# A mixture-of-experts vision block on one core: the combination of a group moves from the first pair of experts to the middle of the second

## The chip, the core and the metric

The kernel runs on one core of one Trainium2 chip, as one launch. Time is device time of that core in microseconds. The kernel before takes 308.21 us in the median of three runs (308.18 to 309.59). Every row of a profile below comes from one profiled execution, whose own time is 309.0 us.

## The reference: what is computed

Eight images of 3 x 128 x 128 become 8 x 64 = 512 tokens of 192 numbers. A self-attention block and a soft mixture of experts follow; nearly all the time goes to the mixture:

```python
xn = _l2norm(x, axis=2)                                   # x: (8, 64, 192)
logits = jnp.einsum('bld,des->bles', xn, phin)            # 32 experts, 32 slots each
d_w = jax.nn.softmax(logits, axis=-1)
c_w = jax.nn.softmax(logits.reshape(b, l, E * S), axis=-1)
slots = jnp.einsum('bld,bles->besd', xn, d_w)
h = jax.nn.gelu(jnp.einsum('besd,edh->besh', slots, w1) + b1[:, None, :], approximate=False)
eo = jnp.einsum('besh,ehd->besd', h, w2) + b2[:, None, :]
return jnp.einsum('bkd,blk->bld', eo.reshape(b, E * S, d), c_w)   # the combination
```

Each expert has a first layer of 192 x 768 and a second of 768 x 192, over 256 rows (32 slots of 8 images). All values are float32.

## The kernel before

**Groups and halves.** The 32 experts go in 8 groups of 4 (`EG`, `NG`), and a group in two halves of a pair of experts: `u = 0` has experts 4j and 4j+1, `u = 1` has 4j+2 and 4j+3. The function `groups` writes group 0 out with `first`, runs the middle ones in a loop, and writes group 7 out with `last`; for TensorE group 1 is written out too. Each engine has its own `body(j, first, last)`, whose order is written by hand. Semaphores tie the engines together, and each engine takes its instructions in the order written.

**Precision.** TensorE works with operands split into a high part (rounded) and a low part (the rest). ScalarE makes the high parts (`w1_split` L390, `w2_split` L396), VectorE the low parts (L567, L573). Every product of the first layer is three matmuls, and the second layer has a matmul of 384 columns (L1064) and one of 192 (L1065) per block, whose two halves are summed afterwards: ScalarE copies the low half (`low_copy` L520) and VectorE adds (`add_low` L776, instruction L784) into `eot`.

**TensorE's order in a half.** `f1_pair` (L989) is the first layer of both experts: `full_rows(0)` (128 contraction rows, 18 matmuls, L1003), `half_rows(0)` and `half_rows(1)` (the other 64 rows, two tiles at a time in the two halves of the array, 36 matmuls, L1019), `full_rows(1)` (18 matmuls). Then come the second layers, `f2` (L1052), four blocks of 12 matmuls: expert a rows 0 and 1, expert a+1 rows 0 and 1. The fourth block of the first half waits for the first `add_low` of its pair, because it uses that bank again (L1058, L1059). Between them, in the first half:
- `combine(j - 1, False)` (L1068) right after `f1_pair`, in groups 1 to 6: 8 products of 128 contraction rows by 64 columns, one for each image, 16 instructions at L1080. They multiply the transposed weights `cwT` by the outputs `eog` of group j-1 and add into the two banks `Y`. It waits for `cwT` and for the landing of all eight output transfers of group j-1 (`eo_in`).
- `weight_transposes(j)` (L1095) after the second block of `f2`: four transposes of the group's combination weights `cws` (made by GpSimd, L310) into bank `G` = 3 of PSUM (L1100). ScalarE copies the bank to `cwT` (L545) after all of `low_copy(0, 1)`.

In the second half, between the second and third block of `f2`, `slots(j + 1)` (L952) makes the inputs of the next group's experts, 32 instructions at L962, into banks 0, 1, 2 and 5. ScalarE makes their high parts (`slots_hi` L421), VectorE their low parts (`slots_lo` L600, instruction L604), and the next group's `f1_pair` waits for the last of these (L1033). The second half's `f1_pair` waits for the copy of `cwT` (L1035), since it uses bank 3 itself.

Groups 6 and 7 are combined after the loop (L1129 to L1131). In group 7 the first half has four more transposes (`sum_transposes` L1087), and VectorE has the sums of the weights there (`totals` L748).

**SyncE's order.** All transfers are issued by SyncE. Per expert i of a group: `for r in range(2)` the output transfer from `eot` to `eog` (L264), each after its `add_low`, the first of the group also after the combination of the group before (L262); then the loads of weights of the expert four further on (`load` L190), after the splits and the GELU that read that buffer. `eot` has four buffers, two per expert of a pair, so `add_low` of the second half waits for the landing of the outputs of the first half (L781), and that of the next first half for those of the second half (L783).

**GpSimd's order.** Per group: `weights(cws, j, ...)` after the transposes of the group before (L353), then the weights `dwn` of the next group's slots.

Of the kernel before, what the change touches and what calls it, by code (L numbers as in the profile page):

```python
# [14 lines left out]
ACT = mybir.ActivationFunctionType  # L15
# [10 lines left out]
EG = 4  # L26
NG = E // EG
# [22 lines left out]
def vit_block(nc, xT, wtokT, wattnA, wattnC, phi, b2, wts, out):  # L50
# [3 lines left out]
    with ctx:  # L54
# [22 lines left out]
        cwT = sb("cwT", [P, NT * P])  # L77
# [52 lines left out]
        eog_last, cwT_last = phT, xT2[:, 0, :]  # L130
# [4 lines left out]
        R = ctx.enter_context(nc.psum_tensor("R", [P, 6, 512], F32))  # L135
        EO = R[:, 4:6, :]
        Y = ctx.enter_context(nc.psum_tensor("Y", [P, 2, 512], F32))
        G = 3
        SLOT_BANKS = (0, 1, 2, 5)


# [24 lines left out]
        w1_hi, w1_lo, w2_hi, w2_lo = (sem(n) for n in ("w1_hi", "w1_lo", "w2_hi", "w2_lo"))  # L166
# [9 lines left out]
        def wait(eng, s, value):  # L176

            if not isinstance(value, int) or value > 0:
                eng.wait_ge(s, value)
# [10 lines left out]
        def load(slot, e):  # L190

            nc.sync.dma_start(raw[:, slot, 0:W1], wts[bass.ds(e, 1), :, 0:W1]).then_inc(w1_in[slot], 16)
            nc.sync.dma_start(raw[:, slot, W1:], wts[bass.ds(e, 1), :, W1:]).then_inc(w2_in[slot], 16)
# [42 lines left out]
        @block.sync  # L236
        def _(sp):
            def tokens_in(t):
                sp.dma_start(xTs[:, t, :, :], xT[t]).then_inc(tok_in[t], 16)

            sp.dma_start(eog[:, 0:PK + 1, :], wtokT).then_inc(wtok_in, 16)
            tokens_in(0)
            tokens_in(1)
            for part, done in ((slice(0, VC), attn_in), (slice(VC, None), vo_in)):
                sp.dma_start(wat[:, part], wattnA[:, part]).then_inc(done, 16)
                sp.dma_start(watC[:, part], wattnC[:, part]).then_inc(done, 16)
            tokens_in(2)
            sp.dma_start(phi_in_rows[:, :], phi).then_inc(phi_in, 16)
            tokens_in(3)
            for e in range(EG):  # L250
                load(e, e)
            sp.dma_start(b2s[:, :], b2).then_inc(b2_in, 16)

            def body(j, first, last):
                for i in range(EG):
                    e = j * EG + i
                    for r in range(2):


                        sp.wait_ge(eo_add, e * 2 + (r + 1))  # L260
                        if i == 0 and r == 0 and not last:
                            wait(sp, comb, j)  # L262
                        at = S * i + SB * r
                        sp.dma_start((eog_last if last else eog)[at:at + SB, :, :], eot[:, 2 * (i % 2) + r, :]).then_inc(eo_in[i], 16)  # L264
                    if not last:

                        sp.wait_ge(w1_lo, e + 1)
                        sp.wait_ge(w2_lo, e + 1)

                        sp.wait_ge(gelu_bank, e * 3 + 3)  # L270
                        load(i, e + EG)

            groups(sp, body)
            for n, t in enumerate((slice(0, 2), slice(2, 3), slice(3, 4))):
                sp.wait_ge(fin_up, t.stop)
                sp.dma_start(out_v[:, t, :], xn[:, t, :]).then_inc(out_done, 16)
            sp.wait_ge(out_done, 48)
# [89 lines left out]
        def _(act):  # L367
# [146 lines left out]
            def body(j, first, last):  # L514
                for u in range(2):
                    a, i = j * EG + 2 * u, 2 * u
                    more = not (last and u == 1)
                    grp, nxt = j + u, (2 * u + 2) % EG

                    def low_copy(second, r):  # L520

                        e = a + second
                        act.wait_ge(f2_bank, e * 2 + (r + 1))
                        wait(act, eo_add, e * 2 + (r - 1))
                        nc.scalar.activation(eol[:, r, :], f2_bank_of(u, second, r)[:, D:2 * D],  # L525
                                             ACT.Copy).then_inc(eo_cp, 1)

                    gelu(a, 0, i, j)
                    gelu(a + 1, 1, i + 1, j)
                    if more:  # L530
                        w1_split(a + 2, 0, nxt, grp)
                    low_copy(0, 0)
                    if more:
                        w1_split(a + 3, 1, nxt + 1, grp)
                    low_copy(0, 1)
                    if u == 1 and not last:
                        slots_hi(j + 1)
                    if last and u == 0:
                        act.wait_ge(gT_mm, 1)
                        nc.scalar.activation(gateT[:, :], R[0:3 * E, 4, :], ACT.Copy).then_inc(gT_up, 1)  # L540
                    if u == 0:
                        act.wait_ge(cwT_mm, j + 1)
                        if not last:
                            wait(act, comb, j)
                        nc.scalar.activation(cwT_last if last else cwT[:, :], R[:, G, :], ACT.Copy).then_inc(cwT_up, 1)  # L545
                    if more:
                        w2_split(a + 2, 0, nxt, grp)
                    low_copy(1, 0)
                    low_copy(1, 1)
                    if more:  # L550
                        w2_split(a + 3, 1, nxt + 1, grp)
# [271 lines left out]
        def _(pe):  # L823
# [128 lines left out]
            def slots(jj):  # L952

                pe.wait_ge(gelu_bank, jj * 12)
                for part in range(2):
                    cols = slice(P * part, P * part + P)
                    for t in range(NT):
                        if part == 0:
                            pe.wait_ge(dwn_up, jj * NT + (t + 1))
                        for par in range(2):  # L960
                            rows = slice(L * par, L * par + L)
                            x = mm(R[:, SLOT_BANKS[2 * part + par], GC * t:GC * t + GC], xnp[rows, t, cols],  # L962
                                   dwn[rows, t, :], start=True, stop=True)
                            if t == NT - 1:
                                x.then_inc(sl_mm, 1)
# [20 lines left out]
                  (slots_first, (40.1, 40.6, 41.1, 41.6,)), (phi_T, (20.2, 24.8,)),  # L986
                  (logits, (29.0, 30.4, 32.0, 33.5, 34.7, 36.2, 37.5, 38.9,)), (keep_busy, (42.4,)))

            def f1_pair(a, j, u):  # L989

                c_products = ((w1h, xCh), (w1h, xCl), (w1l, xCh))
                a_products = ((w1h, xABh), (w1h, xABl), (w1l, xABh))
# [4 lines left out]
                def full_rows(second):  # L997

                    slot = 2 * u + second
                    for t in range(HT):  # L1000
                        c = slice(P * t, P * t + P)
                        for p, (w, x) in enumerate(a_products):
                            y = mm(tile_of(second, t), w[:, second, c], x[:, slot, :],  # L1003
                                   start=(not second and p == 0 and t % 2 == 0), stop=(second == 1 and p == 2),
                                   skip_group_check=True)
                        if second and t % 2:
                            y.then_inc(f1_bank, 1)
# [19 lines left out]
                first = isinstance(a, int) and a == 0  # L1027
# [3 lines left out]
                    pe.wait_ge(far_cp, 2 * NT - 1)  # L1031
                if u == 0:
                    pe.wait_ge(sl_lo, 2 if first else j * 4 + 4 + MORE)  # L1033
                else:
                    pe.wait_ge(cwT_up, j + 1)  # L1035
                    if isinstance(j, int) and j == NG - 1:
                        pe.wait_ge(gT_up, 1)
                full_rows(0)
                if first:
                    pe.wait_ge(sl_lo, 4)  # L1040
# [6 lines left out]
                half_rows(1)  # L1047
                if first:
                    pe.wait_ge(sl_lo, 4 + MORE)
                full_rows(1)  # L1050

            def f2(e, u, second, r):  # L1052
# [42 lines left out]
            def weight_transposes(j):  # L1095

                pe.wait_ge(cws_up, j + 1)
                pe.wait_ge(gelu_bank, j * 12 + 4)
                for t in range(NT):
                    x = nc.tensor.transpose(R[:, G, P * t:P * t + P], cws[:, t, :], ident[:, :])  # L1100
                x.then_inc(cwT_mm, 1)
# [9 lines left out]
            def body(j, first, last):  # L1111
                for u in range(2):
                    a = j * EG + 2 * u
                    f1_pair(a, j, u)
                    if u == 0 and not (first or last):
                        combine(j - 1, False)
                    f2(a, u, 0, 0)
                    f2(a, u, 0, 1)
                    if u == 0:
                        weight_transposes(j)  # L1120
                    if u == 1 and not last:
                        slots(j + 1)
                    f2(a + 1, u, 1, 0)
                    if u == 0 and last:
                        sum_transposes()
                    f2(a + 1, u, 1, 1)
# [53 lines left out]
```

## Time and profile before

| what | value |
|---|---|
| median of 3 runs | 308.21 us (308.18 to 309.59) |
| the profiled execution, its own time | 309.0 us |
| its span, first to last instruction | 307.2 us |
| TensorE, matmuls: busy | 297.9 us, 97% of the span |
| VectorE: busy | 247.2 us, 80% |
| ScalarE: busy | 223.1 us, 73% |
| GpSimd: busy | 63.8 us, 21% |
| DMA queue of SyncE: share of 16 engines' span | 49.2% |
| chain that ended last | 75% TensorE, 9% VectorE, 7% ScalarE, 5% DMA |

The 1.8 us between the profiled execution's time and its span lie before the first and after the last instruction. Group 0 begins at about 48 us and the second layer of the last expert ends at about 298.7 us; a steady group takes 31.6 us. The start of an instruction is a record; the ends of matmuls are modelled and overlap the next ones, so the spacing of starts tells what a matmul costs, and its duration does not. "issue" in a wait means that nothing in the profile shows what the engine waited for.

### The profile page before, as it was taken

What the parts mean: (1) busy time and instruction counts of PE and PEld (TensorE: products, weight loads), DVE (VectorE), ACT (ScalarE), POOL (GpSimd) and SP (SyncE); (2) the same over time, 40 slices, a digit from 0 to 9 for tenths busy, and PEclk for the clock granted to TensorE, in tenths of its full rate; (3) what the DMA queues carried; (4) which work ended last, traced back from release to release, by engine and by line L of the source; (5) the groups of instructions that cost most, each with busy time, mean ns of one, the idle gap of its engine ahead of it and who ended that gap; (6) DMA issues with size and microseconds to landing.
All of it is one profiled execution on the core that took longest, in us unless ns stands there. A gap on an engine that the chain in (4) does not pass through costs nothing.

```text
span 307.2 us, 7610 instructions
## 1 busy us (share of the span) xinstructions
PE 297.9 (97%) x2604; PEld 280.6 (91%) x2604; DVE 247.2 (80%) x437; ACT 223.1 (73%) x486; POOL 63.8 (21%) x111
## 2 busy tenths in 40 slices
PE   8999999999999997999999999999999999998995
PEld 8998778999999996999999999998999899998993
DVE  0568998989787977799888978897889787979751
ACT  1468699879686966596959786887678767877730
POOL 1284567060005000240015000600060006000000
PEclk9999999999999999999999999999999999999999
DMA  7991000083919284655556473737282819190112
GB/s 258 390 411 47 0 2 0 15 274 106 309 36 289 74 208 142 197 167 186 173 157 202 143 216 116 244 98 261 66 293 50 309 37 316 41 320 9 51 37 66
DMA packets 20430, 48.50 MB, mean 158 GB/s; under 512 B 2266, under 2 KB 11452, under 8 KB 20412
## 3 DMA queue, kind: packets, MB, share of 16 engines
q1 hardware_dynamic: 20412, 48.26, 49.2%
q8 instruction: 11, 0.18, 0.2%
q14 instruction: 7, 0.06, 0.1%
HBM read 41.56 MB, written 0.39 MB: 137 GB/s over the span
## 4 chain that ended last, share of the span: by engine, by line
PE 75%; DVE 9%; ACT 7%; DMA 5%; issue 3%; SPq 0%; DVEq 0%; ACTq 0%
PE R L1064 23%; PE R L1003 19%; PE R L1065 10%; PE R L1019 10%; PE R L962 4%; PE Y L1080 3%; PE R L854 3%; ACT hf L412 2%; DMA eog<-eot 2%; DMA pe_exp<-xT_dram 2%; DVE hl L588 1%; DVE mE L677 1%; PE R L1100 1%; DMA phi_in_rows<-eot 1%; DVE pe_exp L685 1%
## 5 line engine op out<-in xcount | busy, mean ns | idle before, releaser
L1064 PE MATMUL R<-w2s,hh 128*128 128x384 f32 x384 | 113.6, 364 | 1.3 <-DVE eot L784 0.8
L1065 PE MATMUL R<-w2s,hl 128*128 128x192 f32 x384 | 96.2, 250 | 0.0
L412 ACT ACTIVATE hf<-R,raw 128x256 f32<-128x256 f32 x192 | 74.0, 505 | 26.3 <-PE R L1019 26.3
L1064 PEld LDWEIGHTS R<-w2s,hh 128*128 128x128 f32 x384 | 72.1, 188 | 4.6 <-issue 1.8
L1065 PEld LDWEIGHTS R<-w2s,hl 128*128 128x128 f32 x384 | 73.3, 191 | 0.0
L588 DVE TENSOR_TENSOR hl<-hf,hh 128x512 fp32r<-128x512 f32 x96 | 65.9, 714 | 2.5
L1003 PE MATMUL R<-xABh,w1h 128*128 128x256 f32 x192 | 56.6, 295 | 0.1
L310 POOL TENSOR_TENSOR dwn<-pe_exp,rE 128x128 f32 (+1 forms) x32 | 18.7, 609 | 174.4 <-DVE rE L711 172.9
L1003 PE MATMUL R<-xABl,w1h 128*128 128x256 f32 x192 | 54.2, 282 | 0.0
L1003 PE MATMUL R<-xABh,w1l 128*128 128x256 f32 x192 | 54.1, 282 | 0.0
L585 DVE CAST hh<-hf 128x512 fp32r<-128x512 f32 x64 | 28.6, 447 | 21.4 <-ACT hf L412 20.8
L525 ACT ACTIVATE eol<-R 128x192 f32<-128x192 f32 x64 | 23.0, 359 | 28.6 <-PE R L1065 27.9
L575 DVE TENSOR_TENSOR w2s<-raw,w2s 128x1152 fp32r<-128x1152 f32 x30 | 40.2, 1339 | 4.4 <-ACT w2s L399 4.2
L570 DVE TENSOR_TENSOR w1l<-raw,w1h 128x1152 fp32r<-128x1152 f32 x30 | 40.5, 1350 | 1.7 <-ACT w1h L394 1.7
L394 ACT ACTIVATE w1h<-raw 128x1152 fp32r<-128x1152 f32 x32 | 39.3, 1227 | 0.0
L1003 PEld LDWEIGHTS R<-xABh,w1h 128*128 128x128 f32 x192 | 36.5, 190 | 2.7 <-issue 0.3
L399 ACT ACTIVATE w2s<-raw 128x1152 fp32r<-128x1152 f32 x32 | 37.5, 1171 | 0.0
L1003 PEld LDWEIGHTS R<-xABl,w1h 128*128 128x128 f32 x192 | 36.6, 191 | 0.0
L1003 PEld LDWEIGHTS R<-xABh,w1l 128*128 128x128 f32 x192 | 36.6, 191 | 0.0
L1019 PE MATMUL R<-xCh,w1h 64*128 64x256 f32 x192 | 28.9, 297 | 0.5 <-issue 0.5
L784 DVE TENSOR_TENSOR eot<-R,eol 128x192 f32<-128x192 f32 x64 | 21.7, 350 | 7.6 <-ACT eol L525 7.6
L1019 PE MATMUL R<-xCl,w1h 64*128 64x256 f32 x192 | 27.2, 279 | 0.0
(187 smaller groups left out, 437.4 us busy)
## 6 DMA issues: line engine op xcount, KB each, us to landing
raw<-wts_dram SPq DMA_DIRECT2D x32, 579.0 KB, 6.0
raw<-wts_dram SPq DMA_DIRECT2D x32, 576.0 KB, 4.1
eog<-eot SPq DMA_DIRECT2D x56, 96.0 KB, 3.0
pe_exp<-xT_dram SPq DMA_DIRECT2D x4, 384.0 KB, 5.8
phi_in_rows<-phi_dram SPq DMA_DIRECT2D x1, 768.5 KB, 7.2
phi_in_rows<-eot SPq DMA_DIRECT2D x8, 96.0 KB, 2.8
eog<-wtokT_dram SPq DMA_DIRECT2D x1, 672.0 KB, 4.5
wat<-wattnA_dram SPq DMA_DIRECT2D x1, 193.0 KB
```

The costliest lines, as they stand in the source:

```text
L394: nc.scalar.activation(w1h[:, par, :], raw[:, slot, 0:W1], ACT.Copy).then_inc(w1_hi, 1)
L399: nc.scalar.activation(w2s[:, par, :, 0:D], raw[:, slot, W1:W1 + W2].rearrange("p (t d) -> p t d", t=HT), ACT.Copy).then_inc(w2_hi, 1)
L412: g = nc.scalar.activation(hf[:, at:at + ROWS], f1_bank_of(slot // 2, par, k)[:, m * ROWS:(m + 1) * ROWS], ACT.Gelu, bias=raw[:, slot, W1 ...
L525: nc.scalar.activation(eol[:, r, :], f2_bank_of(u, second, r)[:, D:2 * D], ACT.Copy).then_inc(eo_cp, 1)
L570: nc.vector.tensor_tensor(w1l[:, par, :], raw[:, slot, 0:W1], w1h[:, par, :].bitcast(F32), ALU.subtract).then_inc(w1_lo, 1)
L575: nc.vector.tensor_tensor(w2s[:, par, :, D:2 * D], raw[:, slot, W1:W1 + W2].rearrange("p (t d) -> p t d", t=HT), w2s[:, par, :, 0:D].bitca ...
L585: nc.vector.tensor_copy(hh[:, par, 2 * k:2 * k + 2, :], hidden(par, k)).then_inc(h_hi, 1)
L588: nc.vector.tensor_tensor(hl[:, par, 2 * k:2 * k + 2, :], hidden(par, k), hh[:, par, 2 * k:2 * k + 2, :].bitcast(F32), ALU.subtract).then_ ...
L1003: y = mm(tile_of(second, t), w[:, second, c], x[:, slot, :], start=(not second and p == 0 and t % 2 == 0), stop=(second == 1 and p == 2), ...
L1019: y = mm(tile_of(second, t), w[rows, second, c], x[rows, slot, :], start=(second == 1 and p == 0 and t in BANK_FIRST), stop=(second == 0 a ...
L1064: mm(bank[:, 0:2 * D], hh[:, par, t, rows], w2s[:, par, t, :], start=(t == 0), stop=False)
L1065: x = mm(bank[:, 0:D], hl[:, par, t, rows], w2s[:, par, t, 0:D], start=False, stop=(t == HT - 1))
```

## The change

- `combine(j - 1, False)` leaves the place after the first half's `f1_pair`. It is now inside the second half's `f1_pair`, between `half_rows(1)` and `full_rows(1)`, again in groups 1 to 6.
- `weight_transposes(j)` goes from the first half (after the second block of `f2`) to the second half (between the first and the second block of `f2`), writes bank 5 in place of bank 3, and waits for the GELU that read bank 5 of the third expert.
- ScalarE's copy of `cwT` goes to the second half, between the first `low_copy` and the split of w1 that followed it.
- The second half's `f1_pair` no longer waits for the copy of `cwT`; `slots` does, since it writes bank 5. In the last group `f1_pair` still waits for `gateT`.
- On SyncE each group goes by pairs: first the loads that follow both experts of the pair, then the four output transfers of the pair.

```diff
-        G = 3
+        G = 5
...
             def body(j, first, last):
-                for i in range(EG):
+                def outputs(i):
                     e = j * EG + i
                     for r in range(2):
                         sp.wait_ge(eo_add, e * 2 + (r + 1))
                         if i == 0 and r == 0 and not last:
                             wait(sp, comb, j)
                         at = S * i + SB * r
                         sp.dma_start((eog_last if last else eog)[at:at + SB, :, :], eot[:, 2 * (i % 2) + r, :]).then_inc(eo_in[i], 16)
+
+                def next_weights(i):
+                    e = j * EG + i
+                    sp.wait_ge(w1_lo, e + 1)
+                    sp.wait_ge(w2_lo, e + 1)
+
+                    sp.wait_ge(gelu_bank, e * 3 + 3)
+                    load(i, e + EG)
+
+                for pair in ((0, 1), (2, 3)):
                     if not last:
-                        sp.wait_ge(w1_lo, e + 1)
-                        sp.wait_ge(w2_lo, e + 1)
-
-                        sp.wait_ge(gelu_bank, e * 3 + 3)
-                        load(i, e + EG)
+                        for i in pair:
+                            next_weights(i)
+                    for i in pair:
+                        outputs(i)
...
                     low_copy(0, 0)
+                    if u == 1:
+                        act.wait_ge(cwT_mm, j + 1)
+                        if not last:
+                            wait(act, comb, j)
+                        nc.scalar.activation(cwT_last if last else cwT[:, :], R[:, G, :], ACT.Copy).then_inc(cwT_up, 1)
                     if more:
                         w1_split(a + 3, 1, nxt + 1, grp)
                     low_copy(0, 1)
...
-                    if u == 0:
-                        act.wait_ge(cwT_mm, j + 1)
-                        if not last:
-                            wait(act, comb, j)
-                        nc.scalar.activation(cwT_last if last else cwT[:, :], R[:, G, :], ACT.Copy).then_inc(cwT_up, 1)
...
             def slots(jj):
                 pe.wait_ge(gelu_bank, jj * 12)
+                pe.wait_ge(cwT_up, jj)
...
-            def f1_pair(a, j, u):
+            def f1_pair(a, j, u, first_group, last_group):
...
                 if u == 0:
                     pe.wait_ge(sl_lo, 2 if first else j * 4 + 4 + MORE)
-                else:
-                    pe.wait_ge(cwT_up, j + 1)
-                    if isinstance(j, int) and j == NG - 1:
-                        pe.wait_ge(gT_up, 1)
+                elif last_group:
+                    pe.wait_ge(gT_up, 1)
...
                 half_rows(1)
                 if first:
                     pe.wait_ge(sl_lo, 4 + MORE)
+                if u == 1 and not (first_group or last_group):
+                    combine(j - 1, False)
                 full_rows(1)
...
             def weight_transposes(j):
                 pe.wait_ge(cws_up, j + 1)
-                pe.wait_ge(gelu_bank, j * 12 + 4)
+                pe.wait_ge(gelu_bank, j * 12 + 9)
...
-                    f1_pair(a, j, u)
-                    if u == 0 and not (first or last):
-                        combine(j - 1, False)
+                    f1_pair(a, j, u, first, last)
                     f2(a, u, 0, 0)
+                    if u == 1:
+                        weight_transposes(j)
                     f2(a, u, 0, 1)
-                    if u == 0:
-                        weight_transposes(j)
                     if u == 1 and not last:
                         slots(j + 1)
```

## Rows read from the trace of the kernel before

**Rows 1.** One steady group by halves: busy us and number of instructions, clock, DMA share, GB/s

```profile
142.54:158.31 15.77, 15.77 (x142) 14.98 (x141) 13.15 (x20) 11.66 (x23) 0.00 (x0) 1.00 0.54 175
158.31:174.13 15.82, 15.82 (x154) 15.23 (x153) 13.95 (x24) 12.90 (x26) 5.03 (x8) 1.00 0.58 175
```

**Rows 2.** Waits of TensorE over the whole span: total us, times, longest us

```profile
PE Y L1080 <- DMA eog<-eot: 1.9, 1, 1.9
```

**Rows 3.** Timeline of TensorE, third group: start us, us, engine, line

```profile
117.94 1.52 PE L1080 MATMUL Y<-eog,cwT 128*64 128x192 f32 x16 [1.90 <-DMA eog<-eot]
```

**Rows 4.** Timeline of TensorE at changes between full, half and combining products

```profile
149.32 0.28 PE L1003 MATMUL R<-xABh,w1l 128*128 128x256 f32 x1
...
151.26 0.25 PE L1065 MATMUL R<-w2s,hl 128*128 128x192 f32 x1
...
162.71 0.28 PE L1019 MATMUL R<-xCh,w1l 64*128 64x256 f32 x2
162.91 0.39 PE L1003 MATMUL R<-xABh,w1h 128*128 128x256 f32 x1
163.14 0.28 PE L1003 MATMUL R<-xABl,w1h 128*128 128x256 f32 x1
...
165.04 0.28 PE L1003 MATMUL R<-xABh,w1l 128*128 128x256 f32 x1
...
165.34 0.25 PE L1065 MATMUL R<-w2s,hl 128*128 128x192 f32 x1
```

**Rows 5.** Timeline of TensorE: weight transposes, and the slots of the next group

```profile
154.48 0.60 PE L1100 MATMUL R<-ident,cws 128*128 128x128 f32 x4
154.84 0.42 PE L1064 MATMUL R<-w2s,hh 128*128 128x384 f32 x1
...
168.65 2.06 PE L962 MATMUL R<-dwn,xnp 64*128 64x128 f32 x32
```

**Rows 6.** Timeline of VectorE and TensorE before the first products of a group

```profile
172.77 1.28 DVE L604 TENSOR_TENSOR xCl<-R,xCh 128x512 fp32r<-128x512 f32 x2
...
174.13 0.35 PE L1003 MATMUL R<-xABh,w1h 128*128 128x256 f32 x1
...
77.07 0.25 PE L1065 MATMUL R<-w2s,hl 128*128 128x192 f32 x1
77.38 0.36 PE L1003 MATMUL R<-xABh,w1h 128*128 128x256 f32 x1
```

**Rows 7.** Timeline of VectorE: first output sum in the first half

```profile
153.91 0.35 DVE L784 TENSOR_TENSOR eot<-R,eol 128x192 f32<-128x192 f32 x1
```

**Rows 8.** Timeline of ScalarE and VectorE in both halves

```profile
155.12 0.60 ACT L545 ACTIVATE cwT<-R 128x512 f32<-128x512 f32 x1
...
164.27 2.33 ACT L412 ACTIVATE hf<-R,raw 128x256 f32<-128x256 f32 x6
...
167.98 0.41 ACT L525 ACTIVATE eol<-R 128x192 f32<-128x192 f32 x1
...
167.30 1.29 DVE L588 TENSOR_TENSOR hl<-hf,hh 128x512 fp32r<-128x512 f32 x2
```

**Rows 9.** The output transfers of line 264: issue on SyncE in ns, and their landing

```profile
L264 SPq DMA_DIRECT2D eog<-eot x56: 547/553/673, 59.2 to 271.1; - x56
...
DMA to landing us min/median/max: 2.7/2.9/6.7
```

**Rows 10.** Timeline of GpSimd and VectorE while both run

```profile
162.70 2.73 POOL L310 TENSOR_TENSOR cws<-pe_exp,tE 128x128 f32 x4
...
164.44 1.54 DVE L588 TENSOR_TENSOR hl<-hf,hh 128x512 fp32r<-128x512 f32 x2
```

**Rows 11.** Timeline of VectorE and TensorE in the last group

```profile
282.40 0.35 DVE L784 TENSOR_TENSOR eot<-R,eol 128x192 f32<-128x192 f32 x1
...
294.76 0.25 PE L1065 MATMUL R<-w2s,hl 128*128 128x192 f32 x1
295.18 0.41 PE L1064 MATMUL R<-w2s,hh 128*128 128x384 f32 x1 [0.17 <-issue]
```

## The prediction

> **What bounds the kernel now.** I looked first at the busy time of the engines in the two halves of one steady group, a half being the pair of experts 4j, 4j+1 (u = 0) or 4j+2, 4j+3 (u = 1). TensorE is busy for 15.77 of 15.77 us and 15.82 of 15.82 us, with a granted clock of 1.00, its level of 2.4 GHz; VectorE has 13.15 and 13.95 us of work, ScalarE 11.66 and 12.90 [rows 1]. So TensorE sets the pace, and a change can help only where its stream has a hole or a product that starts later than it must. The view of waits gives one big hole in the loop: 1.9 us, once, on the transfer of an expert's outputs into eog [rows 2]. The timeline puts it in the third group, ahead of the combination of the second [rows 3]. Then I read TensorE's timeline start by start for delays that count as busy time [rows 4 to 6], and last the queues of VectorE, ScalarE and SyncE, which say what happens when work of TensorE moves from one half to the other [rows 7 to 11].
>
> **Part 1: the wait of the combination.** Combining group j-1 needs the landing of all its outputs, those of its last expert too. In the kernel before it stands behind the first pair's first layer, about 7 us after the half begins. A landing takes 2.9 us in the median and 6.7 us at most [rows 9]; the 6.7 us one fits the hole of 1.90 us [rows 3]. After the change the combination stands some 11 us later (13.8 us of first half plus 4.6 us into the second, less 7). Even a landing of 6.7 us is then past, so the hole goes: **-1.90 us**. Bounds: 0, if it isn't in most runs, and 1.90.
>
> **Part 2: changes of product shape.** Products of the first layer follow each other every 0.12 us (16 steps from 163.14 to 165.04). From the last half-row product to the second full one it takes 0.43 us, 162.71 to 163.14, where two steps are 0.24: a crossing costs 0.19 us [rows 4]. From the last full product over the combination to the second product of the second layer it takes 1.94 us (149.32 to 151.26); without a combination the same two lie 0.30 us apart (165.04 to 165.34). So it costs 1.64 us where it is, its two crossings among them, and between the same neighbours it would be worth 1.26 us of products if each crossing costs 0.19. Put between half rows and full rows it finds a crossing that is paid already, and adds one: 1.26 + 0.19 = 1.45 us. That saves 0.19 us for each of the six combinations in the loop: **-1.14 us**. I can't see a crossing from half rows to 64-column products in this trace. The bounds: it costs another 0.19 and nothing is saved, or it is free and 0.38 is saved; so 0 to 2.28 us. I take the middle, since full-to-half and half-to-full are the nearest rows. The Trainium skill (TensorEngine Tiling (Array Packing), section Key Properties) says that changing the tiling mode drains TensorE; by that rule the count of changes, three before and two after, would give the same saving, and the trace's 0.19 us is its price.
>
> **Part 3: the weight transposes.** Four of them take 154.48 to 154.84, 0.36 us [rows 5]. They go from the first half to the second between the same kind of neighbours: 0 per group. In the last group it isn't quite so. In its first half TensorE waits for an output sum that VectorE ends at 282.75, however early TensorE arrives, so taking the transposes away gains nothing; in its second half they add 0.36, and fill a hole (294.76 to 295.18 is 0.42 where 0.09 is usual) of 0.33 [rows 11]. **+0.03 us**.
>
> **Part 4: the start of a group.** The first layer of the next group waits for the four low parts of its slots. The last of them ends at 172.77 + 1.28 = 174.05 and TensorE starts at 174.13; in the first group 0.31 us lie between the last product and that start, where 0.09 is usual [rows 6]. VectorE's queue sets this. In the new second half TensorE is later there by the combination and the transposes, 1.45 + 0.36 = 1.81 us, while VectorE is later by less: the second expert's GELU began at 164.27 [rows 8]; now its first bank is done 0.12 x 5 + 0.10 + 0.28 us after full rows that start 1.45 us later than 162.91, at 165.35, so it starts 1.1 us later, and all that follows on VectorE no more than that. So 0.7 us of slack come where none is. That gives 0.22 us in the first group and, by the 0.08 us between 174.05 and 174.13, perhaps 0.04 in six others: **-0.45 us** (bounds 0 and 0.7).
>
> **Part 5: the waits that are new, and the queues.** All these I cost at nothing, with this cover.
> - First half: 1.64 and 0.36 us of TensorE's work leave it, and 13.77 us remain against VectorE's 13.15. The fourth product block of the second layer begins at 154.84 + 1.74 = 156.58, so at 154.58 afterwards, and waits for the first output sum, which VectorE ends at 154.26 [rows 5, 7]. Cover 0.32 us; beyond it every tenth is paid six times.
> - The slots now wait for cwT's copy, since bank 5 holds it. ScalarE frees itself at 167.98 + 0.41 = 168.39; 1.1 us later is 169.5; the copy of 0.60 us ends at 170.1 [rows 8]. Slots began at 168.65 and now begin at 170.46 [rows 5]. Cover 0.36 us. Behind the copy on ScalarE stand the next split of w1 and the second low copy, whose readers on VectorE have the 0.7 us of part 4.
> - SyncE holds the outputs of the first pair until the combination ends, some 6.1 us into the second half (162.91 - 158.31 + 1.45). Each issue takes 0.55 us and the landing 2.9 [rows 9], so the first expert's two have landed at 6.1 + 0.55 + 0.55 + 2.9, less than 10.2 us. The first sum of the second half, which writes over that source, stands on VectorE behind low parts that ended at 167.30 + 1.29 = 168.59 and now end near 169.7, 11.4 us into the half, and behind a split of w1 besides [rows 8]. Cover over 1.2 us. Queued behind SyncE's wait are the loads for the second pair only; the four load transfers of the first pair have gone out some 8 us before, and all loads come earlier than now.
> - The outputs of the second pair are issued behind two loads. Their next readers are ten microseconds away: nothing.
> - GpSimd's next weights wait for the transposes, so its 2.73 us of work slide from one half into the other.
>
> **Sum**: -1.90 - 1.14 + 0.03 - 0.45 = -3.46 us. The profiled execution took 309.0 us (span 307.2), so it would give 305.5. The median of the runs, 308.21, lies 0.8 us below that execution. What hangs on one landing is likely to vary, and if the 0.8 is a shorter hole in those runs, they gain 2.7 and end at 305.5; if it is not, they end at 304.75. I forecast between the two, **305.2 us**.
>
> **Rivals.**
> - **The first half becomes VectorE's.** For: cover of 0.32 us only, and 13.15 us of work in 13.77. Against: none of VectorE's inputs there gets later, some get earlier. If 0.3 us more are lost per group, 6 x 0.3 = 1.8: 307.0 us. Chance 0.12.
> - **Only the hole counts, and it is small.** The crossings don't fall, and the usual run has a hole of 1.1 us: 308.2 - 1.1 - 0.45 = 306.7 us. Against: the two crossings of the same size in rows 4. Chance 0.11.
> - **Slower: the new order of SyncE makes the outputs land late.** The sum of the second half waits on the landing of the transfers that the combination held back; behind it on VectorE stand the low parts of the slots, and behind these TensorE. It decides from a landing of 2.9 + 1.2 + 0.7 = 4.8 us on, and each group then loses what is above it. At 8 us that is 3.2 x 6 = 19 us less the 3.4 gained: 324 us; break-even is 5.4 us. For: 6.7 us have been seen once [rows 9]. Against: when these go out, the loads of the first pair are long in. Chance 0.04.
> - **Slower: GpSimd blocks VectorE where VectorE now counts.** Its 2.73 us now lie over the splits of w1 and the slots, where 0.7 us are spare. In the kernel before they lie over low parts of the hidden values: two took 1.54 us beside GpSimd and 1.29 alone [rows 8, 10], so some 0.25 to 0.5 us per 2.73, which the 0.7 covers. If VectorE stood still for all of it, seven groups would lose 2.0 us each: 308.2 - 3.4 + 14 = 319 us. By the Trainium skill (SBUF — State Buffer, section SBUF: two separate sides) the port pair that GpSimd shares with a VectorE operation of two SBUF inputs is an exclusive lock and the later of the two fully blocks; by that rule this rival would hold. The trace doesn't show a block of that size. Chance 0.03.
> - **The change doesn't do what it says**: TensorE stops at the new place because the combination's waits stand between two blocks that had none. All that it waits for is then over 10 us old; within 0.5 us of 308.2. Chance 0.03.
>
> **How the numbers follow.** The forecast has the remaining 0.67. Its own bounds are 308.2 - 1.9 - 2.28 - 0.7 = 303.3 with every saving at its highest, and about 306.2 with the crossings at half and the hole at 1.1. The range takes in the first rival: 303.8 to 307.0; what is left out is the slow rivals and the tails, under 2 in 10. A measurement of this kernel can tell about 0.5%, 1.5 us, from no change, so faster is below 306.7. The forecast is faster nearly always (0.66), the first two rivals half the time (0.11): 0.77. Slower takes the two rivals of 0.07, and the rest is 0.16.
>
> **What would show it.** Right: no wait of the combination for eog; each combination starts between half rows and full rows and takes about 1.45 us from the start of one to the start of the other; a group lasts 31.3 to 31.4 us, its halves 13.7 to 13.8 and 17.6; the start of a group follows the last product by 0.09. Wrong: TensorE waiting for the first output sum in the first half, or for cwT before the slots (the first rival); VectorE idle ahead of an output sum of the second half with an eog transfer as the cause (the third); low parts of the slots or splits of w1 of over 1.6 us beside GpSimd (the fourth); a combination that takes 1.64 us in its new place (the second).

## The result and the profile after

| | before | changed |
|---|---|---|
| median | 308.19 us (308.14 to 309.59, 4 runs) | 305.53 us (305.18 to 305.59, 4 runs) |
| ratio, 95% interval | 1 | 0.9909 (0.9889 to 0.9928) |
| profiled execution, its time and span | 309.0, 307.2 us | 305.52, 303.7 us |
| TensorE busy | 297.9 us | 295.3 us |
| GpSimd busy | 63.8 us | 74.8 us |
| a steady group | 31.59 us | 31.35 us |

The forecast was 305.2 us (303.8 to 307.0), with a chance of 0.77 for faster. In a later set of runs the changed kernel took 305.36 us against 307.96 (e11 below).

The view of busy time in one steady group by halves, after the change (from, to; sum; busy us and count of TensorE, its weight loads, VectorE, ScalarE, GpSimd; clock; DMA share; GB/s). It answers to [rows 1]:

```profile
140.12:153.78 13.66, 13.66 (x123) 13.39 (x121) 11.37 (x19) 10.73 (x22) 0.00 (x0) 1.00 0.56 193
153.78:171.47 17.69, 17.69 (x174) 16.75 (x173) 15.83 (x25) 13.51 (x27) 6.55 (x8) 1.00 0.49 164
```

TensorE still has no hole, but the halves are 13.66 and 17.69 us in place of 15.77 and 15.82: 2.11 us left the first, 1.87 came to the second, and 0.24 us are gone. The forecast was 13.7 to 13.8 and 17.6.

The waits of TensorE, longest first, against [rows 2]:

```profile
PE R L1071 <- DVE eot L790: 1.2, 1, 1.2
PE R L835 <- POOL mhalf L289: 1.1, 1, 1.1
PE R L860 <- DMA pe_exp<-xT_dram: 0.8, 1, 0.8
```

The combination (now L1087) isn't among them. The longest landing of an output transfer was 6.9 us in this execution, more than the 6.7 us that made the hole of [rows 3], and nothing waited for it. That is no test of the new place: this transfer was one of a third expert, issued at 136.94 and in at 143.83, and in its old place, after the full product at 146.85, the combination would not have waited either.

```profile
DMA to landing us min/median/max: 2.7/3.2/6.9
```

TensorE's timeline around the combination in its new place, against [rows 4]:

```profile
158.17 0.28 PE L1026 MATMUL R<-xCh,w1l 64*128 64x256 f32 x2
158.38 1.52 PE L1087 MATMUL Y<-eog,cwT 128*64 128x192 f32 x16
159.83 0.39 PE L1010 MATMUL R<-xABh,w1h 128*128 128x256 f32 x1
160.05 0.28 PE L1010 MATMUL R<-xABl,w1h 128*128 128x256 f32 x1
```

From the last half-row product to the second full one are 1.88 us (158.17 to 160.05). Without a combination they were 0.43, so it adds 1.45 us there; in its old place it added 1.64.

**Where the 3.45 us of span went.** From the start of the half rows of one group's first pair to the next group's, less the same before: group 0 -0.13; group 1 -0.23; group 2 -2.19, the hole of 1.96 and 0.23 more; groups 3 to 6 -0.24, -0.23, -0.23 and -0.30; in group 7, up to its last second layer, +0.02. Ahead of the first group +0.09, after the last second layer nothing.

**The covers that part 5 of the prediction named.** Timelines of VectorE, TensorE and ScalarE in that group, against [rows 5 to 8]:

```profile
151.44 0.35 DVE L790 TENSOR_TENSOR eot<-R,eol 128x192 f32<-128x192 f32 x1
...
152.07 0.36 PE L1071 MATMUL R<-w2s,hh 128*128 128x384 f32 x1
...
164.80 0.62 ACT L543 ACTIVATE cwT<-R 128x512 f32<-128x512 f32 x1
...
165.99 0.38 PE L969 MATMUL R<-dwn,xnp 64*128 64x128 f32 x2
...
169.38 1.27 DVE L610 TENSOR_TENSOR xCl<-R,xCh 128x512 fp32r<-128x512 f32 x2
...
171.47 0.30 PE L1010 MATMUL R<-xABh,w1h 128*128 128x256 f32 x1
```

Read in pairs: the first output sum ends at 151.79 and the fourth block starts at 152.07, 0.28 us of cover (0.32 forecast; 2.35 before). The copy of cwT ends at 165.42 and the slots start at 165.99, 0.57 us (0.36 forecast). The low parts of the slots end at 170.65 and the next group starts at 171.47, 0.82 us (0.7 forecast; 0.08 before).

### The profile page after: what moved, and what is told of

Its sections match the earlier page's. It is cut to its first block, busy times and chain, and to the rows that moved or that the text cites. A ratio compares the mean times of both kernels' runs of the same rounds, so it can differ in the third digit from the quotient of the medians.

```text
span 303.7 us, 7603 instructions
## 1 busy us (share of the span) xinstructions
PE 295.3 (97%) x2604; PEld 279.1 (92%) x2604; DVE 247.7 (82%) x437; ACT 221.3 (73%) x486; POOL 74.8 (25%) x111
## 4 chain that ended last, share of the span: by engine, by line
PE 83%; DVE 7%; ACT 6%; DMA 2%; issue 1%; SPq 0%; DVEq 0%; ACTq 0%
PE R L1071 24%; PE R L1010 22%; PE R L1026 11%; PE R L1072 11%; PE R L969 5%; PE Y L1087 4%; PE R L860 3%; DMA pe_exp<-xT_dram 2%; ACT hf L418 1%; PE R L1107 1%; DVE mE L683 1%; DVE hl L594 1%; DVE pe_exp L691 1%; ACT w2s L405 1%; ACT pe_exp L502 1%
## 5 line engine op out<-in xcount | busy, mean ns | idle before, releaser
L594 DVE TENSOR_TENSOR hl<-hf,hh 128x512 fp32r<-128x512 f32 x96 | 64.3, 698 | 3.3
L316 POOL TENSOR_TENSOR dwn<-pe_exp,rE 128x128 f32 (+1 forms) x32 | 20.0, 649 | 127.0 <-DVE rE L717 125.4
L576 DVE TENSOR_TENSOR w1l<-raw,w1h 128x1152 fp32r<-128x1152 f32 x30 | 41.9, 1396 | 0.0
L316 POOL TENSOR_TENSOR cws<-pe_exp,tE 128x128 f32 (+1 forms) x32 | 30.1, 968 | 38.8 <-PE R L1107 38.8
L531 ACT ACTIVATE eol<-R 128x192 f32<-128x192 f32 x64 | 23.7, 370 | 20.8 <-PE R L1072 20.8
L405 ACT ACTIVATE w2s<-raw 128x1152 fp32r<-128x1152 f32 x32 | 38.2, 1193 | 0.0
```

What stands on the lines that cost most here:

```text
L316: return nc.gpsimd.tensor_tensor(dst[:, t, :].rearrange("p (e s) -> p e s", s=S), pe_exp[:, t, bass.ds(j * GC, GC)].rearrange("p (e s) -> ...
L405: nc.scalar.activation(w2s[:, par, :, 0:D], raw[:, slot, W1:W1 + W2].rearrange("p (t d) -> p t d", t=HT), ACT.Copy).then_inc(w2_hi, 1)
L576: nc.vector.tensor_tensor(w1l[:, par, :], raw[:, slot, 0:W1], w1h[:, par, :].bitcast(F32), ALU.subtract).then_inc(w1_lo, 1)
L594: nc.vector.tensor_tensor(hl[:, par, 2 * k:2 * k + 2, :], hidden(par, k), hh[:, par, 2 * k:2 * k + 2, :].bitcast(F32), ALU.subtract).then_ ...
```

## The experiments

Twelve runs, in three sets (e1 to e4, e5 to e8, e9 to e12), each on a chip of its own; a set shares its runs of the kernel before. Diffs are against the changed kernel unless said otherwise.

**e1: the kernel before, profiled again.**

> The kernel before, unchanged, profiled once more. Theory: the hole ahead of the third group's combination (1.90 us in the first profile, execution 309.0) depends on one landing, and an execution that takes 308.2 us has a hole of about 1.1 us; time less hole is the same in both, 307.1 us to 0.2 us. Rival: the hole is 1.9 us again in an execution of 308.2 us, and the 0.8 us lie elsewhere (ahead of the first group, or around the span).

It took 308.28 us. The timeline ahead of the third group's combination, in the first profile (the start of the hole of [rows 3]) and then in this one:

```profile
115.77 0.28 PE L1003 MATMUL R<-xABh,w1l 128*128 128x256 f32 x1
```

```profile
115.90 0.28 PE L1003 MATMUL R<-xABh,w1l 128*128 128x256 f32 x1
117.17 0.38 PE L1080 MATMUL Y<-eog,cwT 128*64 128x192 f32 x2 [0.99 <-DMA eog<-eot]
```

From start to start 1.27 us where 0.21 is usual: the hole costs 1.06 us here, and 1.96 by the same reading in the first profile (it ran from 115.77 to 117.94, 2.17 us). Time less hole is 307.2 and 307.0 us. The theory holds: the hole varies, and its 0.90 us of difference is more than the 0.7 us between these two executions.

**e2: only SyncE's order, in the kernel before.** The diff is the SyncE part of the change alone.

> The kernel before with only SyncE's new order: loads of a pair's successors first, then the pair's outputs. Theory: the hole goes, because the loads are out of the way when the last expert's outputs are issued; 307.1 us, ratio 0.9965, TensorE's group time 31.59 us as before, and no wait of the combination for eog. Rival (the place of the combination alone removes the hole): outputs of the second pair are now issued behind two loads, 2.3 MB, their landing grows to 5 us and more and the hole appears in every group: 309 to 313 us.

307.11 us (306.62 to 307.47, 10 runs) against 307.92, ratio 0.9971 (0.9959 to 0.9983). Landings of the outputs, and a steady group of it:

```profile
DMA to landing us min/median/max: 2.7/2.9/4.6
```

```profile
140.24:171.84 31.60, 31.60 (x295) 30.22 (x293) 27.11 (x43) 24.57 (x49) 5.03 (x8) 1.00 0.50 175
```

The longest landing falls from 6.7 to 4.6 us, no hole is left, and the group stays at 31.60 us. So the order of SyncE removes the hole with the combination where it was, and that is all it brings: 0.8 us in the median (0.5 to 1.3 by the interval), the size of the hole in the usual run by this pair of medians. The rival is out.

**e3: the changed kernel with SyncE's old order.**

```diff
-                for pair in ((0, 1), (2, 3)):
-                    if not last:
-                        for i in pair:
-                            next_weights(i)
-                    for i in pair:
-                        outputs(i)
+                for i in range(EG):
+                    outputs(i)
+                    if not last:
+                        next_weights(i)
```

> The changed kernel with SyncE's old order (outputs and loads of each expert in turn). The first expert's outputs, and behind them its load, are then held until the combination in the second half. Theory: no gain is lost as long as the loads land in time: 305.5 us, landing of outputs longer (4 to 6 us) because the held loads go out between them. Rival: the outputs of the first pair land too late behind the loads for the first sums of the second half, VectorE waits for them, and behind it the slots' low parts: 0.5 to 2 us per group, 308.5 to 317 us.

334.88 us, ratio 1.0863 (1.082 to 1.0906): far beyond both. Its longest waits outside GpSimd, the two longest of TensorE, and SyncE's and ScalarE's timelines in the second half of one group:

```profile
DVE w1l L570 <- ACT w1h L394: 30.1, 12, 3.3
ACT hf L412 <- PE R L1020: 29.8, 15, 3.3
ACT w1h L394 <- DMA raw<-wts_dram: 29.4, 12, 3.1
...
PE R L1065 <- DVE eot L784: 10.0, 6, 1.8
PE R L963 <- ACT cwT L537: 7.9, 5, 1.7
```

```profile
134.00 1.22 SPq L264 DMA_DIRECT2D eog<-eot  x2
135.67 0.34 SPq L192 DMA_DIRECT2D raw<-wts_dram  x1
136.19 0.34 SPq L193 DMA_DIRECT2D raw<-wts_dram  x1
136.65 1.25 SPq L264 DMA_DIRECT2D eog<-eot  x2
138.33 0.34 SPq L192 DMA_DIRECT2D raw<-wts_dram  x1
```

```profile
139.40 1.17 ACT L394 ACTIVATE w1h<-raw 128x1152 fp32r<-128x1152 f32 x1 [1.72 <-DMA raw<-wts_dram]
...
144.34 1.17 ACT L394 ACTIVATE w1h<-raw 128x1152 fp32r<-128x1152 f32 x1 [3.07 <-DMA raw<-wts_dram]
```

The combination ends at 133.8 in this group. SyncE had stood still for it, and with it the load of w1 behind the first outputs, issued at 135.67. ScalarE wanted that buffer 2 us later and waited 1.72 us, and 3.07 us for the next one; VectorE waits behind ScalarE, TensorE behind both. I had expected the outputs' landing to be what hurts. It was the weights: my list of what is queued behind SyncE's wait held for the new order, and for the old one I hadn't drawn it up. So the new order is no extra of this change, it is what the move stands on, and it is worth 29 us here.

This run also says something of the new place. The last output of group 1 was issued at 115.36 us and landed at 121.56. The first half's last full product starts at 120.86, so in its old place the combination would have started at 121.07 and waited 0.5 us. It started at 132.39, and TensorE has no wait for eog in this run.

**e4: the combination back in its old place.**

```diff
-                if u == 1 and not (first_group or last_group):
-                    combine(j - 1, False)
                 full_rows(1)
...
                     f1_pair(a, j, u, first, last)
+                    if u == 0 and not (first or last):
+                        combine(j - 1, False)
```

> The changed kernel with the combination back in its old place, after the first half's first layer; transposes and SyncE's order stay changed. Theory: each of six combinations costs one more crossing between product shapes, 0.19 us, so +1.1 us; the start of a group still has its slack; if no hole comes back 306.7 us, with a hole of 1 to 2 us 307.7 to 308.7 us. Rival (the crossing is free and only the hole counted): 305.5 us without a hole.

306.81 us (306.39 to 307.19, 9 runs), ratio 0.9961 (0.9945 to 0.9977), no hole. One of its groups:

```profile
109.07:140.65 31.58, 31.58 (x294) 30.20 (x293) 27.41 (x43) 24.45 (x49) 6.58 (x8) 1.00 0.51 176
```

The forecast of 306.7 is met, and the rival is out. Of the 0.23 us that this group has above 31.35 us, the crossing is 0.19; the other 0.04 stand in the 12 products ahead of the slots (1.90 us from start to start for 1.86).

**e5: the combination one block later.** `combine` stands after `full_rows(1)` in place of before it.

> The changed kernel with the combination one block later: after the second half's full rows, ahead of the second layer, and no longer between half rows and full rows. Theory: one more crossing for each of six combinations and nothing else, so +1.1 us, 306.6 us on a chip where the changed kernel takes 305.5; group time 31.55 us in place of 31.36, no new wait. Rival (the crossing costs nothing of its own): 305.5 us and 31.36 us per group.

306.42 us (306.23 to 306.95, 5 runs), ratio 0.9948 (0.9934 to 0.9961). A group, and a wait that is new:

```profile
122.22:153.76 31.54, 31.54 (x294) 30.20 (x293) 27.15 (x43) 24.45 (x49) 4.25 (x8) 1.00 0.54 175
```

```profile
DVE eot L790 <- DMA eog<-eot: 6.2, 6, 1.0
```

31.54 us for 31.35, the 0.19 us of a crossing again, in the other half. A block of 2.26 us now lies on the other side of the combination, and TensorE's time changes by nothing but that. The expectation said "no new wait", and there is one: VectorE waits 1.0 us for the landing of the outputs in each of six groups. The outputs are held back 2.35 us longer, and VectorE comes to its sum 1.3 us earlier, since the full rows no longer stand behind the combination. So the landing's cover in the changed kernel is 2.35 + 1.3 - 1.0, about 2.6 us, against "over 1.2 us" in the prediction; read there directly, the first expert's outputs have landed at 163.82 and the sum starts at 166.39. This wait costs TensorE nothing: the low parts of the slots still end ahead of the next group.

**e6: SyncE's old order for the second pair only.**

```diff
-                for pair in ((0, 1), (2, 3)):
-                    if not last:
-                        for i in pair:
-                            next_weights(i)
-                    for i in pair:
-                        outputs(i)
+                if not last:
+                    for i in (0, 1):
+                        next_weights(i)
+                for i in (0, 1):
+                    outputs(i)
+                for i in (2, 3):
+                    outputs(i)
+                    if not last:
+                        next_weights(i)
```

> The changed kernel with SyncE's old order for the second pair alone (outputs of expert 2, its load, outputs of expert 3, its load), which is where the late landing of the kernel before came from; the first pair's loads still go ahead. Theory: with the combination in its new place the order of the second pair doesn't matter, since its outputs have 20 us to land: 305.5 us, no wait for eog, the longest landing 6 us or so. Rival: the later loads of the second pair reach the splits of w1 too late or push the first pair's outputs: more than 1 us above the changed kernel, with ScalarE waiting for raw.

306.16 us (305.63 to 306.36, 4 runs), ratio 0.9937 (0.9922 to 0.9953), with no wait for eog or raw and groups of 31.36 us, as in the changed kernel. So only the first pair's loads had to move. In the profiled execution, 305.63 us, nothing is lost; the other three took 306.1 to 306.4 us, and no trace shows why. The longest landing was 4.8 us, not 6, and it was in before the old place too, so this run doesn't show that the new place withstands a late one.

**e7: GpSimd's products twice.**

```diff
                 for t in range(NT):
                     x = weights(cws, j, t, tE)
+                for t in range(NT):
+                    x = weights(spare, j, t, tE)
```

> The changed kernel with GpSimd's four weight products of a group made twice (the second time into a spare tile, which nothing reads). Theory: VectorE loses 0.2 us or so per 2.7 us of GpSimd, the slots' low parts have 0.8 us to spare, so nothing moves: 305.5 us to 0.3. Rival (an exclusive lock that VectorE loses): VectorE stands still for up to 4 us in each group beyond its slack: 3 us times seven, 320 us or more.

305.86 us (305.44 to 306.04, 4 runs), ratio 0.9921 (0.9906 to 0.9936), 0.3 us above the changed kernel. GpSimd and VectorE in one group, with the least, median and greatest ns of GpSimd's first four:

```profile
165.12 4.03 POOL L317 TENSOR_TENSOR cws<-pe_exp,tE 128x128 f32 x4 [5.76 <-PE R L1110]
169.12 1.47 POOL L317 TENSOR_TENSOR spare<-pe_exp,tE 128x128 f32 x4
```

```profile
L317 POOL TENSOR_TENSOR cws<-pe_exp,tE x4: 393/1090/1569, 165.1 to 168.8; 128x128 f32 x4
```

```profile
165.45 1.56 DVE L579 TENSOR_TENSOR w1l<-raw,w1h 128x1152 fp32r<-128x1152 f32 x1
...
167.19 1.34 DVE L579 TENSOR_TENSOR w1l<-raw,w1h 128x1152 fp32r<-128x1152 f32 x1
```

The same four products take 4.03 us over VectorE's splits of w1 and 1.47 us when VectorE works on the slots. VectorE's first split is 1.56 us for 1.35, its second isn't touched. So there is a conflict, and GpSimd bears 2.6 us of it and VectorE 0.2. A free product takes 0.39 us; two of the first four take 1.51 and 1.57 us, each over one split. This is the lock that the Trainium skill describes (SBUF — State Buffer, section SBUF: two separate sides): whichever starts first has the shared ports for its whole instruction, and the other stands still. The trace agrees for both engines: GpSimd's second and third product each wait for most of a split, and VectorE's first split, which finds a product under way, waits for the rest of it, 0.21 us. The changed kernel has the same durations there (1.56 us for its first split), so the loss is not of e7's making. The doubling added no GpSimd work beside the splits of this group: the second four products stand beside the slots' low parts, which read PSUM and take 0.68 us with them and without them.

In group 0 the second four do meet low parts of the hidden values, and there they cost TensorE something: that group lasts 31.86 us and not 31.51, from half rows to half rows. VectorE there in this run, and in the changed kernel:

```profile
53.91 1.69 DVE L597 TENSOR_TENSOR hl<-hf,hh 128x512 fp32r<-128x512 f32 x2
```

```profile
53.72 1.29 DVE L594 TENSOR_TENSOR hl<-hf,hh 128x512 fp32r<-128x512 f32 x2
```

So GpSimd is harmless where VectorE has slack, and not everywhere.

**e8 and e12: a version that beats both.** In the last group the four extra transposes are followed by a hole: 1.22 us idle, and 1.81 us from start to start, where the transposes alone are 0.36. The first output sum comes late there, since VectorE makes the sums of weights ahead of it.

```diff
+                    if u == 0 and last:
+                        totals()
                     h_split(a, 0)
                     h_split(a + 1, 1)
-                    if u == 0 and last:
-                        totals()
...
                     add_low(1, 1)
+                    if u == 1 and last:
+                        token_sums()
```

(`token_sums` is the reduction and the reciprocal at the end of `totals`.)

> A version that might beat both: the changed kernel with the last group's sums of weights made on VectorE ahead of the hidden values of the first half, in VectorE's idle time of 1.2 us there, and the last two small ones at the end. Theory: the hole of 1.46 us at the last group's extra transposes goes, because the first output sum no longer queues behind 2 us of small operations: 304.1 us, ratio to the kernel before 0.986 to 0.987. Rival: the hidden values start 0.6 us late and the first block of the second layer waits instead: 304.7 to 305.5 us.

304.15 us (303.76 to 304.5, 4 runs), ratio 0.9869 (0.9853 to 0.9885). The changed kernel and this one at that place:

```profile
277.51 0.60 PE L1099 MATMUL R<-ident,uR 128*96 128x128 f32 x4
279.32 0.44 PE L1071 MATMUL R<-w2s,hh 128*128 128x384 f32 x1 [1.22 <-DVE eot L790]
```

```profile
277.70 0.60 PE L1104 MATMUL R<-ident,uR 128*96 128x128 f32 x4
278.06 0.42 PE L1076 MATMUL R<-w2s,hh 128*128 128x384 f32 x1
```

1.81 us have become 0.36, the last group is 1.48 us shorter up to its last second layer, and the rival's wait for hidden values isn't there. Once more, on one chip with the changed kernel:

> The version with the last group's sums first, on the same chip as the changed kernel: 1.4 us under it, ratio to the kernel before 0.987. Rival: the difference was between chips, and they lie within 0.5 us.

304.19 us (303.36 to 304.49, 6 runs), ratio 0.9876 (0.9854 to 0.9899), 1.2 us under e11, whose fastest run took 304.83.

**e11: the changed kernel again.**

> The changed kernel once more, beside the kernel before on the same chip as the next one. Theory: ratio 0.991 to 0.992, 305.4 to 305.8 us; six groups of 31.36 us. Rival: the first ratio was that of its chip, and this one lies above 0.994.

305.36 us (304.83 to 306.33, 6 runs), ratio 0.9919 (0.9894 to 0.9943).

**e9 and e10: the cover of the first half, used up on purpose.**

```diff
                     if more:
                         w1_split(a + 2, 0, nxt, grp)
+                    if u == 0 and not last:
+                        sums_of(j + 1)
                     add_low(0, 0)
...
                     add_low(1, 1)
-                    if u == 0 and not last:
-                        sums_of(j + 1)
```

> The changed kernel with the sums for the next group's slots (0.97 us on VectorE) moved within the first half, from behind its four output sums to ahead of the first. Theory: the cover of 0.28 us between the first output sum and the fourth block of the second layer is used up, and TensorE waits 0.97 - 0.28 = 0.7 us in each of groups 0 to 6: 305.5 + 4.8 = 310.3 us, slower than the kernel before; the wait is named as the one for eot. Rival: TensorE makes up for it later in the half, since VectorE is not late at its end: 305.5 to 306.5 us.

311.44 us, ratio 1.0113 (1.0085 to 1.0141): the changed kernel of e11 and 6.1 us. TensorE's wait over the whole span, and the place in one group:

```profile
PE R L1071 <- DVE eot L790: 5.3, 8, 1.2
```

```profile
154.65 0.25 PE L1072 MATMUL R<-w2s,hl 128*128 128x192 f32 x1
155.45 0.44 PE L1071 MATMUL R<-w2s,hh 128*128 128x384 f32 x1 [0.55 <-DVE eot L790]
```

0.80 us from start to start where 0.09 is usual: 0.71 us, the 0.7 that was expected, and 0.08 more for the restart. Groups 1 to 6 last 32.15 to 32.19 us for 31.36 and group 0 32.40 for 31.51, which makes 5.8 of the 6.1 us. TensorE doesn't make up for it: 0.97 us of VectorE's work that only changes its place in the queue costs 0.8 us or more in each of seven groups.

> The same move in the kernel before. Theory: there the cover is 2.35 us in groups 1 to 6 and 0.33 us in group 0, so only group 0 loses, 0.6 us: 308.7 us. Rival: 308.1 plus 4.8 as in the changed kernel, if the cover isn't what makes the difference.

308.08 us, ratio 1.0002 (0.9985 to 1.002). In the kernel before the same move costs nothing on balance. Of the 0.6 us expected for group 0, 0.27 are left: its fourth block starts 0.58 us later, but with the sums out of VectorE's way later on the next group starts 0.09 us after the last product (77.45 to 77.54) and no longer 0.31 as in [rows 6]. The steady groups give the 0.27 back, at 31.55 us each for 31.59: the starts of the next groups have gained the slack that part 4 looked for, without any move of the combination.

## Why the prediction was right

- **Part 1, the hole: the size for the profiled execution was right, 1.90 forecast and 1.96 found; the reason was half of it.** I gave the whole of it to the later place. e2 shows that the loads ahead of the outputs remove it alone. For the place alone there is one small case, the 0.5 us of e3, and an argument: the last landing of group 1 came 13.5 us ahead of its combination in the changed kernel (113.57 and 127.02), so one of 6.7 us would be covered. No run has the old order of both pairs, a landing that late and groups of the usual length, so that the place is enough is argued more than shown.
- **The median.** Of my two branches the first was the true one: e1 shows that an execution of 308.3 us has a hole of 1.06 us, and by e2 the hole is worth 0.8 us in the median, so the usual run could gain about 1 and not 1.9. The working gave 305.5 for that case, and 305.53 was measured. The step that failed is "I forecast between the two"; it cost 0.3 us, of which a difference between chips may be part (305.36 us in e11).
- **Part 2, the crossings: right.** 0.19 us for each of six combinations, by the rows after, by e4 and by e5. The crossing from half rows to 64-column products, which the trace before didn't have, costs what the others do.
- **Part 3, the transposes: right**, 0 per group. The last group lost 0.02 us in all where 0.03 was to be lost.
- **Part 4, the group's start: right in kind, a little high.** About -0.05 us in each of six later starts, but group 0 gained 0.12 and not 0.22. Its fourth block waits for VectorE after the change; that group's cover of 0.33 us was smaller than the 0.36 us taken away, and I had taken the cover from a steady group only.
- **Part 5, the covers: right**, 0.28, 0.57, 0.82 and 2.6 us against 0.32, 0.36, 0.7 and "over 1.2". The last was less tight than I thought. e9 shows that the thinnest is real.
- **The rivals.** The first half did not become VectorE's; e9 shows how little was missing. The late landing didn't come: the outputs that the combination holds back landed in 3.0 to 3.4 us, and in e5 they came late for VectorE and TensorE lost nothing. GpSimd takes 0.21 us per group from VectorE, out of slack. The lock is there, so the sentence that by that rule this rival would hold read too much into it: an instruction of VectorE stood still for the rest of one product of 0.39 us, not for all four.

Together: the terms in the trace are -1.96, -1.14, and -0.35 for the rest, -3.45 us against -3.46 forecast for the profiled execution. That it agrees to 0.01 us is luck: the starts gave less than forecast and the hole a little more.

## What to carry to other kernels

Where one engine is full, look at the spacing of its starts at each change of shape, and put a block with a third shape where a change is paid for already. Before a step is moved, write down for each queue what stands behind the waits that move with it: here the same move without its new order of transfers costs 29 us. And after a move, list the covers that are left; a cover of 0.28 us cost nothing as long as it held, and 0.97 us of work put into it made the kernel slower than the one it replaced.

## What the runs showed of the hardware

Two things I had not expected. GpSimd's product of 128 x 128 took 0.39 us beside VectorE's work on PSUM and up to 1.57 us beside a split of w1, while VectorE lost 0.21 us of 1.35 once per group (e7 and the changed kernel). Each engine waited for one instruction of the other, so the engine with the short instructions lost more. And the landing of a 96 KB transfer varied from 2.6 to 9.8 us (the longest in e5, issued 1.2 us behind the last of four loads), with a median of 2.9 to 3.3 in every version, so its median says little about what a kernel must be able to wait for.
